# Routing all four groups from turned residuals with softmax on pairs of groups, and making the second norm on GpSimd alone

## The chip, the core and the metric

The kernel runs on one core of a Trainium2 chip. The metric is the device time of one execution in microseconds. TensorE (PE), VectorE (DVE), ScalarE (ACT), GpSimd (POOL) and the DMA queues (most of them issued by SyncE, SP) work side by side and meet at semaphores that the program writes out by hand.

## What is computed

A transformer block with modulation by a condition: attention without a softmax between tokens (linear attention), and then a mixture of 16 experts, each of which takes its 128 best tokens of each batch, beside a shared expert.

```python
# B, N, D = 2, 1024, 128; H = 16 heads; E = 16 experts, F = 256, cap = 128
sa, ca, ga, sb, cb, gb = split(silu(c) @ wmod)          # per batch
h = layernorm(x) * (1 + ca) + sa
x = x + ga * linear_attention(h)                        # relu(q), relu(k), decay
h = layernorm(x) * (1 + cb) + sb                        # the second norm
scores = softmax(h @ gate_w.T)                          # routing, over experts
w, idx = top_k(scores per expert, cap)                  # 128 tokens per expert and batch
out = scatter_add(expert_mlp(h[idx]) * w)
x = x + gb * (out + shared_mlp(h))
```

## The kernel before

The 2048 tokens are 16 tiles of 128, in four groups of four tiles; groups 0 and 1 are batch 0, groups 2 and 3 batch 1. A group of 512 columns is the unit of nearly all work. Each engine has its own list of instructions, written out in the order of the calls in its block; nothing reorders them, so the order of work is the order of the calls, and a wait holds everything behind it on its engine.

*Start.* TensorE runs warm-up matmuls, then the modulation products (`modulations`, L1098) in two parts. Per group, VectorE takes the statistics (`norm_stats`, L700 and L703), ScalarE the square root (`norm_std`, L520), VectorE the reciprocal (`norm_factors`, L709), and the norm `xhat` is made half by GpSimd (`normalise`, L432) and half by VectorE (`normed`, L715). TensorE transposes it (L1117), ScalarE scales and shifts it into `hT` (`modulated`, L538), and TensorE makes key and query of it. The bias of the keys is a small bf16 matmul (L1131) of parts that VectorE prepares in four dependent steps (L740 to L747).

*Attention and residual.* `attend`, `turn_attention` and `project` on TensorE alternate with `divide` on VectorE and `attention_out` on ScalarE. VectorE adds the residual (`residual`, L833) into `xg`, in the order 0, 2, 1, 3.

*Second norm and routing.* Statistics, root and reciprocal as before. For groups 0 and 1 GpSimd makes two tiles of `xhat` and ScalarE the other two (`normalise_b`, which needs the product `shift_b` from VectorE, L722); for groups 2 and 3 GpSimd makes all four. The logits of groups 0 and 1 come from `hT` (`route`, L1209). Those of groups 2 and 3 come from the residual itself, turned by TensorE (`turn_x1`) and copied by ScalarE (`turned_x1`), with a gate matrix that holds the modulation (`route_x1`, L1224); VectorE then multiplies by the reciprocal and adds a row. Softmax runs a group at a time (`soften_in`) and ends by batch (`exponents`, `soften_out`).

*Selection.* TensorE transposes the scores (L1313), and VectorE finds the 128 best of 32 rows with 16 rounds of max and replace (L914, L917), merges, and counts (L938, L940). Beside it TensorE makes the shared expert: 16 gate and up matmuls (`shared_in_up`, w = 0 to 15, L1235), which ScalarE evacuates in pairs (`gelu_s`, `up_s`) and GpSimd multiplies to `hid_s` (L467), with the transposes of groups 2 and 3 of the norm behind w = 3 and w = 5, then six down matmuls (L1239) and matmuls whose result nobody reads (`keep_busy`, L1093). Then comes the matmul of the counts (L1337), which opens the building of the lists, and the 32 pairs of expert and batch up to the end.

## Time and profile before

| | us |
|---|---|
| median of 3 runs | 151.56 (151.1 to 151.7) |
| profiled execution | 151.19 |
| its span | 149.4 |
| TensorE busy in the span | 141.8 (95%) |
| VectorE busy | 102.2 (68%) |
| GpSimd busy | 89.3 (60%) |
| ScalarE busy | 71.3 (48%) |

The span runs from the first to the last instruction of the trace, and 1.8 us of the execution lie around it. All times of steps below are microseconds from the start of the span. A float32 matmul stands as two pieces in the trace (x2), and a TensorE piece in a timeline shows a longer duration than the distance to the next one, since matmuls overlap; in the chain of waits the pieces stand with the time that they add.

### The profile page before, as it was taken

The numbers are of one execution on the slowest core, as the hardware profiler recorded it, in microseconds if no ns is written. First come the engines' busy times: TensorE is split into PE (matmuls) and PEld (weight loads), VectorE is DVE, ScalarE is ACT, GpSimd is POOL, SyncE is SP. The second block draws the span as 40 slices with busy tenths as digits, with TensorE's granted clock in tenths as the row PEclk, the third lists the DMA queues.
The fourth block names the chain that finished last, engine by engine and source line by source line (L and its number), as shares of the span: only waits on it lengthen the run. The fifth ranks groups of instructions, "written<-read, shape, count | busy, mean of one in ns | idle before, by whom it ended". The sixth has DMA issues, their size and how long they took to land.

```text
span 149.4 us, 2761 instructions
## 1 busy us (share of the span) xinstructions
PE 141.8 (95%) x898; PEld 109.1 (73%) x898; DVE 102.2 (68%) x351; ACT 71.3 (48%) x169; POOL 89.3 (60%) x90
## 2 busy tenths in 40 slices
PE   6989999999988999999989999999999999999991
PEld 3657688898744544444459899989899989989860
DVE  2788725999888999989646555746572754657772
ACT  5335232436699765000856445436463634645440
POOL 0454406904799577400777878778878787888000
PEclk9999999999999999999999999999999999999999
DMA  4899500024733200100122666765644766533767
GB/s 104 264 359 403 210 4 0 0 70 120 209 96 80 28 2 0 20 2 4 40 59 59 143 169 143 159 149 131 176 104 98 175 133 153 143 57 35 161 199 221
DMA packets 19507, 17.49 MB, mean 117 GB/s; under 512 B 3731, under 2 KB 16406, under 8 KB 19494
## 3 DMA queue, kind: packets, MB, share of 16 engines
q1 hardware_dynamic: 16416, 14.04, 30.7%
q0 software_dynamic: 2928, 3.29, 13.8%
q8 instruction: 7, 0.11, 0.4%
q14 instruction: 6, 0.05, 0.1%
q10 hardware_dynamic: 150, 0.00, 0.1%
HBM read 13.19 MB, written 4.13 MB: 116 GB/s over the span
## 4 chain that ended last, share of the span: by engine, by line
PE 84%; DVE 8%; ACT 3%; issue 2%; DVEq 0%; ACTq 0%
PE psum L1412 19%; PE psum L1436 12%; PE psum L1425 11%; PE psum L1235 8%; PE psum L1239 4%; PE psum L1133 3%; PE psum L1087 3%; PE psum L1124 2%; PE psum L1146 2%; PE psum L1406 2%; PE psum L1117 2%; PE psum L1093 2%; PE psum L1175 2%; PE psum L1356 1%; PE psum L1209 1%
## 5 line engine op out<-in xcount | busy, mean ns | idle before, releaser
L481 POOL DMA_INDIRECT xe<-xhat_rows,chosen_row x32 | 32.0, 1000 | 18.7 <-DVE chosen_row L988 9.3
L1412 PE MATMUL psum<-xeT,wring 128*128 128x128 f32 x256 | 33.8, 275 | 0.0
L1412 PEld LDWEIGHTS psum<-xeT,wring 128*128 128x128 f32 x256 | 31.2, 192 | 1.4
L1028 DVE TENSOR_TENSOR hid_e<-gelu_e,psum 128x256 f32<-128x256 f32 x32 | 13.5, 421 | 25.7 <-ACT gelu_e L650 25.5
L491 POOL DMA_INDIRECT base_rows<-weighed,chosen_row x13 | 22.1, 1704 | 4.0 <-issue 3.4
L645 ACT ACTIVATE xeT<-psum,mod,scale_b 128x128 f32<-128x128 f32 x32 | 14.6, 456 | 15.9 <-PE psum L1406 15.9
L1425 PE MATMUL psum<-wring,hid_e 128*128 128x128 f32 x128 | 20.6, 284 | 0.0
L650 ACT ACTIVATE gelu_e<-psum 128x256 f32<-128x256 f32 x32 | 12.3, 384 | 13.4 <-PE psum L1412 13.4
L1425 PEld LDWEIGHTS psum<-wring,hid_e 128*128 128x128 f32 x128 | 16.8, 191 | 1.5 <-DVE hid_e L1028 0.6
L1436 PE MATMUL psum<-back,eo_hi 128*128 128x512 f32 x38 | 16.6, 436 | 0.0
L1436 PE MATMUL psum<-back,eo_lo 128*128 128x512 f32 x38 | 15.0, 394 | 0.0
L1235 PE MATMUL psum<-hT,wshared 128*128 128x512 f32 x32 | 14.6, 595 | 0.2 <-ACT gelu_s L619 0.2
L1023 DVE TENSOR_SCALAR back<-iota_sb,chosen_at 128x1024 fp32r<-128x1024 f32 x19 | 14.7, 771 | 0.0
L432 POOL TENSOR_SCALAR xhat<-xg,moments,rstd 128x128 f32<-128x128 f32 x12 | 9.7, 819 | 7.0 <-DVE rstd L709 7.0
L432 POOL TENSOR_SCALAR xhat<-x_sb,moments,rstd 128x128 f32<-128x128 f32 x8 | 6.7, 840 | 9.7 <-DVE rstd L709 9.7
L467 POOL TENSOR_TENSOR hid_s<-gelu_s,up_s 128x512 f32<-128x512 f32 x8 | 10.1, 1270 | 3.3 <-ACT up_s L621 3.3
L634 ACT ACTIVATE sign<-psum,select_sb 128x128 bf16<-128x128 f32 x12 | 4.2, 374 | 12.5 <-PE psum L1356 12.5
L1235 PEld LDWEIGHTS psum<-hT,wshared 128*128 128x128 f32 x32 | 5.7, 190 | 5.8 <-issue 5.2
L1406 PE MATMUL psum<-const_sb,xe 128*128 128x128 f32 x32 | 8.8, 275 | 0.2 <-ACT sign L634 0.2
L659 ACT ACTIVATE eo_hi<-psum,xe 128x128 fp32r<-128x128 f32 x19 | 7.0, 368 | 3.2 <-PE psum L1425 2.3
L449 POOL TENSOR_TENSOR xg<-x_sb,bo_gated 128x512 f32<-128x512 f32 x4 | 5.1, 1304 | 5.4 <-DVE kv_heads L810 5.4
L1037 DVE SCALAR_TENSOR_TENSOR eo_lo<-psum,xe,eo_hi 128x128 fp32r<-128x128 f32 x19 | 6.7, 351 | 1.8 <-ACT eo_hi L659 1.3
(190 smaller groups left out, 253.9 us busy)
## 6 DMA issues: line engine op xcount, KB each, us to landing
wring<-in_wexp SPq DMA_DIRECT2D x16, 384.0 KB, 3.5
x_sb<-in_x SPq DMA_DIRECT2D x4, 256.0 KB, 4.6
base_rows<-xg SPq DMA_DIRECT2D x4, 256.0 KB, 3.2
xhat_rows<-xhat SPq DMA_DIRECT2D x4, 256.0 KB, 2.9
xhat<-base_rows SPq DMA_DIRECT2D x4, 256.0 KB, 3.4
iota_sb<-in_iota SPq DMA_DIRECT2D x1, 512.0 KB, 6.0
xe<-xhat_rows,chosen_row POOLq DMA_INDIRECT x32, 2.9
out_y<-x_sb SPq DMA_DIRECT2D x2, 256.0 KB, 2.5
```

The source lines that it names most:

```text
L432: pool.tensor_scalar(xhat[:, g * GT + t, 0:D], src[:, g * GT + t, :], moments[:, m, 0:1], rstd[:, m:m + 1], op0=ALU.subtract, op1=ALU.mult ...
L481: pool.indirect_dma_start(out=xe[:, i % XSLOTS, :], out_offset=None, in_=xhat_rows[b], in_offset=bass.IndirectOffsetOnAxis(ap=chosen_row[: ...
L491: pool.indirect_dma_start(out=base_rows[b], out_offset=bass.IndirectOffsetOnAxis(ap=chosen_row[:, e, b:b + 1], axis=0), in_=weighed[:, sca ...
L645: act.activation(xeT[:, i % GSLOTS, :], xeT_ps[:, (i % GSLOTS) * P:(i % GSLOTS + 1) * P], ACT.Identity, scale=scale_b[:, b:b + 1], bias=mo ...
L650: act.activation(gelu_e[:, i % GSLOTS, :, :], tiled(gu_ps[i % 2][:, 0:F]), ACT.Gelu).then_inc(gelu_done, 1)
L1023: dve.tensor_scalar(back[:, k % BSLOTS, :], iota_sb[:, :], chosen_at[:, e, b:b + 1], None, op0=ALU.is_equal).then_inc(back_done, 1)
L1028: dve.tensor_tensor(hid_e[:, i % GSLOTS, :, :], gelu_e[:, i % GSLOTS, :, :], tiled(gu_ps[i % 2][:, F:2 * F]), op=ALU.mult).then_inc(hid_do ...
L1235: pe.matmul(tiled(turns[w % 3]), wshared[:, j * P:(j + 1) * P], group(hT, c), start=True, stop=True).then_inc(shared_mm, 1)
L1406: pe.transpose(xeT_ps[:, (i % GSLOTS) * P:(i % GSLOTS + 1) * P], xe[:, i % XSLOTS, 0:D], ident).then_inc(xeT_mm, 1)
L1412: last = pe.matmul(gu_ps[i % 2][:, j * P:(j + 1) * P], wring[:, w_slot(i), j * P:(j + 1) * P], xeT[:, i % GSLOTS, :], start=True, stop=True)
L1425: last = pe.matmul(eo_ps[:, 0:D], hid_e[:, i % GSLOTS, f, :], wring[:, w_slot(i), (2 * FT + f) * P:(2 * FT + f + 1) * P], start=f == 0, st ...
L1436: last = pe.matmul(acc[b * GPB + c], part[:, k % BSLOTS, :], back[:, k % BSLOTS, c * GN:(c + 1) * GN], start=False, stop=ends and part is ...
```

## The change

All four groups are routed from the turned residual, in the order 0 to 3: `route` now takes `x1T` for every group, the modulated gate matrix has one part per batch, and the scores of two groups lie in neighbouring PSUM banks, so that `soften_in` handles a batch with four operations of 128 columns. ScalarE's `normalise_b` and VectorE's `shift_b` are gone, and GpSimd makes all tiles of the second norm; the first product of the shared expert stands in GpSimd's list ahead of group 3's norm. Residuals follow the order 0 to 3. The reciprocals of groups 1 and 2 stand behind all statistics. The start is written in another order on TensorE, ScalarE and VectorE, with two filler matmuls gone (one there, one of 256 columns ahead of the turned residuals), and the matmul of the MoE gate stands behind w = 7 instead of w = 5.

```diff
+        raw_ps = (banks(6), banks(7), banks(2), banks(3))
...
-            return GT if n >= GROUPS + GPB else GT // 2
+            return GT if n >= GROUPS else GT // 2
...
-        SOFTENED = (2, 3, 0, 1)
-
-        RESIDUALS = (0, 2, 1, 3)
-
-        def residuals_until(g):
-            return RESIDUALS.index(g) + 1
+        def x1_place(g):
+            return (g + GPB) % GROUPS
...
-            for n in range(GROUPS, 2 * GROUPS):
+            def hidden_of_shared(c, f):
+                pool.wait_ge(shared_done, 2 * (c * FT + f + 1))
+                pool.tensor_tensor(hid_s[:, c, f, :], gelu_s[:, c % 2, f, :], up_s[:, c % 2, f, :],
+                                   op=ALU.mult).then_inc(shid_done, 1)
+
+            for n in range(GROUPS, 2 * GROUPS - 1):
                 normalise(n, xg)
-
+            hidden_of_shared(0, 0)
+            normalise(2 * GROUPS - 1, xg)
+            hidden_of_shared(0, 1)
             pool.wait_ge(score_done, B)
             pool.tensor_tensor(score_rows[:, :, :], expd[:, :, :], rtotal[:, :].unsqueeze(2).to_broadcast([P, TILES, E]),
                                op=ALU.mult).then_inc(score_rows_done, 1)
-
-            for c in range(GROUPS):
+            for c in range(1, GROUPS):
                 for f in range(FT):
-                    pool.wait_ge(shared_done, 2 * (c * FT + f + 1))
-                    pool.tensor_tensor(hid_s[:, c, f, :], gelu_s[:, c % 2, f, :], up_s[:, c % 2, f, :],
-                                       op=ALU.mult).then_inc(shid_done, 1)
-
-
+                    hidden_of_shared(c, f)
...
             norm_std(0)
+            modulated_a(0)
             norm_std(1)
-            modulated_a(0)
             norm_std(2)
+            modulated_a(1)
+            norm_std(3)
             query(0)
-            modulated_a(1)
             modulated_a(2)
-            norm_std(3)
+            sums_of_keys(0)
             query(1)
-            sums_of_keys(0)
+            scaled_sums(0)
             modulated_a(3)
-            scaled_sums(0)
+            query(2)
             sums_of_keys(1)
             scaled_sums(1)
-            query(2)
             query(3)
...
-                act.wait_ge(x1T_mm, g - GPB + 1)
-                act.activation(group(x1T, g - GPB), tiled(y_ps[g]), ACT.Copy).then_inc(x1T_done, 1)
+                act.wait_ge(x1T_mm, g + 1)
+
+                act.wait_ge(o_mm, x1_place(g) + 1)
+                act.activation(group(x1T, x1_place(g)), tiled(raw_ps[g]), ACT.Copy).then_inc(x1T_done, 1)
...
+            turned_x1(0)
+            norm_std(GROUPS)
             attention_out(2)
-            norm_std(GROUPS)
             attention_out(3)
-            normalise_b(0)
+            norm_std(GROUPS + 1)
+            turned_x1(1)
+            norm_std(GROUPS + 2)
             turned_x1(2)
-            norm_std(GROUPS + 1)
             modulated_b(0)
-            normalise_b(1)
             turned_x1(3)
-            norm_std(GROUPS + 2)
             norm_std(GROUPS + 3)
-            modulated_b(1)
+            exponents(0)
             exponents(1)
-            exponents(0)
...
-                    act.activation(gelu_s[:, c % 2, f, :], turns[(2 * n) % 3], ACT.Gelu).then_inc(shared_done, 1)
+                    act.activation(gelu_s[:, c % 2, f, :], shared_ps[(2 * n) % 3], ACT.Gelu).then_inc(shared_done, 1)
+                    if n == 0:
+                        modulated_b(1)
                     act.wait_ge(shared_mm, 2 * n + 2)
-                    act.activation(up_s[:, c % 2, f, :], turns[(2 * n + 1) % 3], ACT.Copy).then_inc(shared_done, 1)
+                    act.activation(up_s[:, c % 2, f, :], shared_ps[(2 * n + 1) % 3], ACT.Copy).then_inc(shared_done, 1)
                     if (c, f) == (0, FT - 1):
                         modulated_b(2)
                     elif (c, f) == (1, 0):
                         modulated_b(3)
+                    elif (c, f) == (1, FT - 1):
                         act.wait_ge(gb_mm, 1)
                         act.activation(gb_row[:, :, :], tiled(gb_ps[:, 0:B * D]), ACT.Copy).then_inc(gbrow_done, 1)
...
-            normed(0)
...
+            normed(0)
+            dve.wait_ge(mod_mm, 1)
+            dve.tensor_copy(mod[:, MOD_SA * B:(MOD_SA + 1) * B], mod_ps[0][:, MOD_SA * P:MOD_SA * P + B]).then_inc(mod_steps, 1)
+            dve.tensor_scalar_add(scale_a[:, :], mod_ps[0][:, MOD_CA * P:MOD_CA * P + B], 1.0).then_inc(mod_steps, 1)
...
-            dve.wait_ge(mod_mm, 2)
...
+            key(0)
             norm_factors(2)
...
-            key(0)
-            normed(2)
+            dve.wait_ge(mod_mm, 2)
+            dve.tensor_copy(tiled(mod[:, MOD_GA * B:], B), tiled(mod_ps[1])[:, :, 0:B]).then_inc(mod_steps, 1)
+            dve.tensor_scalar_add(scale_b[:, :], mod_ps[1][:, (MOD_CB - MOD_GA) * P:(MOD_CB - MOD_GA) * P + B], 1.0).then_inc(mod_steps, 1)
             dve.wait_ge(x_in[3], 16)
             norm_stats(3, x_sb)
+            normed(2)
...
+            norm_factors(3)
+            key(1)
...
-            def soften_in(g):
...
-
-                    logits = raw_logits[:, g, :, :]
-                    dve.tensor_tensor(raw_logits[:, g - GPB, :, :], tiled(y_ps[g])[:, :, 0:E],
-                                      rstd[:, (GROUPS + g) * GT:(GROUPS + g + 1) * GT].unsqueeze(2).to_broadcast([P, GT, E]),
-                                      op=ALU.mult).then_inc(raw_steps, 1)
-                    dve.wait_ge(raw_steps, 2 * (g - GPB) + 1)
-                    dve.tensor_tensor(logits, raw_logits[:, g - GPB, :, :], gate_shift[:, :].unsqueeze(1).to_broadcast([P, GT, E]),
-                                      op=ALU.add).then_inc(raw_steps, 1)
-                    dve.wait_ge(raw_steps, 2 * (g - GPB) + 2)
-                dve.tensor_reduce(top[:, at], logits, axis=AX_X, op=ALU.max).then_inc(top_done, 1)
-                dve.wait_ge(top_done, nth + 1)
-                dve.tensor_tensor(shifted[:, at, :], logits, top[:, at].unsqueeze(2).to_broadcast([P, GT, E]),
+            def soften_in(b):
+
+                groups, at = slice(b * GPB, (b + 1) * GPB), slice(b * TPB, (b + 1) * TPB)
+                norms = rstd[:, TILES + b * TPB:TILES + (b + 1) * TPB].rearrange("p (g t) -> p g t", t=GT)
+                mine = logits[:, groups, :, :].rearrange("p g t e -> p (g t) e")
+                dve.wait_ge(logit_mm, (b + 1) * GPB)
+                dve.tensor_tensor(raw_logits[:, groups, :, :], raw_pair(b), norms.unsqueeze(3).to_broadcast([P, GPB, GT, E]),
+                                  op=ALU.mult).then_inc(raw_steps, 1)
+                dve.wait_ge(raw_steps, b + 1)
+                dve.tensor_tensor(mine, raw_logits[:, groups, :, :].rearrange("p g t e -> p (g t) e"),
+                                  gate_shift[:, b:b + 1, :].to_broadcast([P, TPB, E]), op=ALU.add).then_inc(logit_done, 1)
+                dve.wait_ge(logit_done, b + 1)
+                dve.tensor_reduce(top[:, at], mine, axis=AX_X, op=ALU.max).then_inc(top_done, 1)
+                dve.wait_ge(top_done, b + 1)
+                dve.tensor_tensor(shifted[:, at, :], mine, top[:, at].unsqueeze(2).to_broadcast([P, TPB, E]),
                                   op=ALU.subtract).then_inc(shift_done, 1)
 
...
-            norm_factors_b(0)
-            residual(2)
+            norm_factors(GROUPS)
             residual(1)
             norm_stats(GROUPS + 1, xg)
+            residual(2)
+            norm_stats(GROUPS + 2, xg)
             residual(3)
-            norm_factors_b(1)
-            norm_stats(GROUPS + 2, xg)
             norm_stats(GROUPS + 3, xg)
+            norm_factors(GROUPS + 1)
             norm_factors(GROUPS + 2)
+            soften_in(0)
             norm_factors(GROUPS + 3)
-            soften_in(2)
-            soften_in(3)
-            soften_in(0)
             soften_in(1)
+            soften_out(0)
             soften_out(1)
-            soften_out(0)
...
+                    pe.wait_ge(att_done, GROUPS)
+                    if n >= GROUPS + 2:
+                        pe.wait_ge(hT_done, n - 1)
                 for t in range(GT):
                     if t == GT // 2 and n < GROUPS:
                         pe.wait_ge(xhat_dve, (n + 1) * GT // 2)
-                    elif t == GT // 2 and n < GROUPS + GPB:
-                        pe.wait_ge(xhat_act, (g + 1) * GT // 2)
...
             def route(g):
-                if g == 0:
-                    pe.wait_ge(attn_in, 16)
-                pe.wait_ge(hT_done, GROUPS + g + 1)
+                pe.wait_ge(x1T_done, g + 1)
                 for t in range(GT):
...
+                    last = pe.matmul(tiled(raw_ps[g][:, t * P:(t + 1) * P], E), x1T[:, x1_place(g) * GT + t, :],
+                                     gate_raw[:, g // GPB:g // GPB + 1, :].to_broadcast([P, P // E, E]), start=True, stop=True)
                 last.then_inc(logit_mm, 1)
...
+            pe.wait_ge(silu_steps, 3)
+            pe.wait_ge(mod_a_in, 16)
+            modulations(0, MOD_SA, MOD_GA)
+            keep_busy(warm_ps, 1, GN // 2)
+            bias_of_keys(0)
             pe.wait_ge(ident_in, 16)
             transposes(0)
-            keep_busy(warm_ps, 1)
-            shift_of_values()
-            pe.wait_ge(bk_steps, 4)
-            pe.wait_ge(wkv_in, 16)
-            key(0)
+            pe.wait_ge(mod_b_in, 16)
+            modulations(1, MOD_GA, MOD_GB + 1)
             pe.wait_ge(wq_in, 16)
             query(0)
+            key(0)
+            shift_of_values()
             transposes(1)
             sum_keys(0)
+            key(1)
             transposes(2)
-            key(1)
             query(1)
+            sum_keys(1)
             key(2)
-            sum_keys(1)
-            spread_gates()
             transposes(3)
             turn_sums(0)
-            sum_keys(2)
+            query(2)
+            spread_gates()
             key(3)
             values_of(0)
-            query(2)
+            sum_keys(2)
             sum_keys(3)
...
+            turn_x1(0)
             project(1)
+            route(0)
+            turn_attention(3)
             project(2)
-            turn_attention(3)
-            keep_busy(warm_ps, 1, GN // 2)
+            project(3)
+            turn_x1(1)
             turn_x1(2)
-            project(3)
             transposes(GROUPS)
-            route_x1(2)
+            route(1)
             turn_x1(3)
+            route(2)
+            route(3)
             pe.wait_ge(shared_in, 16)
             shared_in_up(0)
-            route_x1(3)
+
+            pe.wait_ge(x1_done, 3)
+            shared_in_up(1)
             transposes(GROUPS + 1)
-            route(0)
-            route(1)
-
-            pe.wait_ge(x1_done, residuals_until(1))
-            shared_in_up(1)
-            pe.wait_ge(shift_done, GROUPS)
+
+            pe.wait_ge(raw_steps, B)
             shared_in_up(2)
...
                     transposes(GROUPS + 2)
                 if w == 5:
                     transposes(GROUPS + 3)
+                if w == 7:
                     pe.wait_ge(gbdiag_done, B)
-                    pe.wait_ge(hT_done, GROUPS + 3)
+                    pe.wait_ge(hT_done, 2 * GROUPS)
                     pe.matmul(gb_ps[:, 0:B * D], ones[:, 0:P], gb_diag[:, :, :].rearrange("p b d -> p (b d)"), start=True, stop=True)\
                         .then_inc(gb_mm, 1)
...
+                if c == 0:
+
+                    pe.wait_ge(shared_done, max(w for w in range(2 * FT * GROUPS) if w % 3 == 1) + 1)
```

The start on TensorE, from the first modulation products to the first query and key. L1098 (after: L1079) are modulation products, L1093 (L1074) a filler, L1117 (L1094) transposes of the norm, L1244 (L1221) the shift of the values, L1131 (L1109) the bias, L1133 (L1118) the key, L1124 (L1101) the query. Before:

```order
L1098 MATMUL psum<-silu_c,early_sb 128x128 x2
L1093 MATMUL psum<-ones 128x256
L1098 MATMUL psum<-silu_c,early_sb 128x128 x4
L1117 MATMUL psum<-const_sb,xhat 128x128 x4
L1093 MATMUL psum<-ones 128x512
L1244 MATMUL psum<-wv_shift,ones 128x256
L1131 MATMUL psum<-bk_parts,ones_rows 128x512
L1133 MATMUL psum<-attn_sb,hT 128x128 x4
L1124 MATMUL psum<-hT,attn_sb 128x512
```

And after:

```order
L1079 MATMUL psum<-silu_c,early_sb 128x128 x2
L1074 MATMUL psum<-ones 128x256
L1109 MATMUL psum<-bk_parts,ones_rows 128x512
L1094 MATMUL psum<-const_sb,xhat 128x128 x4
L1079 MATMUL psum<-silu_c,early_sb 128x128 x4
L1101 MATMUL psum<-hT,attn_sb 128x512
L1118 MATMUL psum<-attn_sb,hT 128x128 x4
L1221 MATMUL psum<-wv_shift,ones 128x256
```

The bias moved ahead of the transposes, the second modulation products behind them, and the 512-column filler is gone.

VectorE, from the fourth group of `divide` to the last reciprocal of the second norm; L833 (after: L823) is a residual, L700 and L703 (L695, L698) statistics, L709 (L704) a reciprocal. Before:

```order
L709 RECIPROCAL rstd<-std 128x4
L722 SCALAR_TENSOR_TENSOR shift_b<-moments,rstd 128x4
L833 TENSOR_TENSOR xg<-xg,psum 128x512 x2
L700 BN_STATS stats<-xg 128x6 x4
L703 BN_AGGR moments<-stats 128x2 x4
L833 TENSOR_TENSOR xg<-xg,psum 128x512
L709 RECIPROCAL rstd<-std 128x4
L722 SCALAR_TENSOR_TENSOR shift_b<-moments,rstd 128x4
L700 BN_STATS stats<-xg 128x6 x4
L703 BN_AGGR moments<-stats 128x2 x4
L700 BN_STATS stats<-xg 128x6 x4
L703 BN_AGGR moments<-stats 128x2 x4
```

And after:

```order
L704 RECIPROCAL rstd<-std 128x4
L823 TENSOR_TENSOR xg<-xg,psum 128x512
L695 BN_STATS stats<-xg 128x6 x4
L698 BN_AGGR moments<-stats 128x2 x4
L823 TENSOR_TENSOR xg<-xg,psum 128x512
L695 BN_STATS stats<-xg 128x6 x4
L698 BN_AGGR moments<-stats 128x2 x4
L823 TENSOR_TENSOR xg<-xg,psum 128x512
L695 BN_STATS stats<-xg 128x6 x4
L698 BN_AGGR moments<-stats 128x2 x4
L704 RECIPROCAL rstd<-std 128x4 x2
```

The reciprocal of group 1 stood behind two statistics and ahead of the last two; now it and that of group 2 stand behind all four.

GpSimd, from the diagonal of the MoE gate (`gb_diag`) to the first gather. The 12 tiles of `xhat<-xg` before are two each of groups 0 and 1 and four each of groups 2 and 3. Before:

```order
L456 TENSOR_SCALAR gb_diag<-const_sb,gates 128x128 x2
L432 TENSOR_SCALAR xhat<-xg,moments,rstd 128x128 x12
L461 TENSOR_TENSOR score_rows<-expd,rtotal 128x256
L467 TENSOR_TENSOR hid_s<-gelu_s,up_s 128x512 x8
L499 DMA xe<-xhat_rows,first_row 128x144
```

And after:

```order
L457 TENSOR_SCALAR gb_diag<-const_sb,gates 128x128 x2
L433 TENSOR_SCALAR xhat<-xg,moments,rstd 128x128 x12
L460 TENSOR_TENSOR hid_s<-gelu_s,up_s 128x512
L433 TENSOR_SCALAR xhat<-xg,moments,rstd 128x128 x4
L460 TENSOR_TENSOR hid_s<-gelu_s,up_s 128x512
L469 TENSOR_TENSOR score_rows<-expd,rtotal 128x256
L460 TENSOR_TENSOR hid_s<-gelu_s,up_s 128x512 x6
L502 DMA xe<-xhat_rows,first_row 128x144
```

Now the 12 tiles are those of groups 0 to 2, one product of the shared expert follows, and the four tiles of group 3 come behind it. On TensorE the transposes of group 3's norm stand behind w = 5 as before, with ten shared matmuls behind them.

## Rows read from the trace of the kernel before

**Rows 1.** The page: granted clock of TensorE, in tenths, 40 slices of the span.

```profile
PEclk9999999999999999999999999999999999999999
```

**Rows 2.** The chain of waits, start to attention: start us, us, what.

```profile
1.44 3.78 PE psum L1087 x4
...
9.26 0.77 ACT hT L538
...
10.16 0.37 PE psum L1131
10.53 1.09 PE psum L1133 x8
11.62 0.86 PE psum L1124 x2
...
14.25 0.32 PE psum L1131
...
18.06 0.90 PE psum L1146 x8
...
24.41 0.98 PE psum L1175 x8
```

**Rows 3.** Timeline of the start: start, us, engine, line, operation [idle before <- releaser].

```profile
6.74 0.23 DVE L740 CAST bk_high<-bk_sb 3x128 bf16<-3x128 f32 x1
6.83 1.05 PE L1098 MATMUL psum<-silu_c,early_sb 128*128 128x128 f32 x8
...
7.62 0.34 DVE L747 SCALAR_TENSOR_TENSOR bk_parts<-bk_middle,bk_sb,bk_rest 3x128 bf16<-3x128 bf16 x1
7.72 0.60 PE L1117 MATMUL psum<-const_sb,xhat 128*128 128x128 f32 x4
...
9.05 0.30 ACT L520 ACTIVATE std<-moments,early_sb 128x4 f32<-128x4 f32 x1 [3.67 <-DVE moments L703]
```

**Rows 4.** Timeline of VectorE, second norm, first sort round, last count.

```profile
34.12 1.28 DVE L833 TENSOR_TENSOR xg<-xg,psum 128x512 f32<-128x512 f32 x2
...
37.13 0.17 DVE L709 RECIPROCAL rstd<-std 128x4 f32<-128x4 f32 x1
...
37.42 0.87 DVE L700 BATCH_NORM_STATS2 stats<-xg 128x6 f32<-128x128 f32 x4
...
39.51 0.15 DVE L709 RECIPROCAL rstd<-std 128x4 f32<-128x4 f32 x1
...
45.46 0.43 DVE L914 MAX8 best<-psum 128x8 f32<-128x256 f32 x1 [0.53 <-PE psum L1313]
...
65.94 0.09 DVE L940 DVE_READ_ACCUMULATOR least_up<-psum,least 128x1 f32 x1
```

**Rows 5.** The chain of waits, from softmax to the matmul of the counts.

```profile
43.60 1.28 ACT L619
...
48.90 0.44 PE psum L1117 x4
...
63.50 2.58 PE psum L1093 x6
66.17 0.35 PE psum L1337 x2
```

**Rows 6.** Timeline of TensorE, the projections of groups 1 and 2.

```profile
31.85 2.01 PE L1200 MATMUL psum<-wo_gated,attT 128*128 128x128 f32 x16
```

**Rows 7.** Groups by line and shape, VectorE: busy us, mean ns | idle before.

```profile
L922 DVE TENSOR_TENSOR merged<-best,partner 128x128 f32<-128x128 f32 x1 | 0.3, 292 | 0.0
```

**Rows 8.** Timeline of GpSimd, second norm.

```profile
34.12 1.56 POOL L432 TENSOR_SCALAR xhat<-xg,moments,rstd 128x128 f32<-128x128 f32 x2 [4.46 <-DVE rstd L709]
37.40 1.57 POOL L432 TENSOR_SCALAR xhat<-xg,moments,rstd 128x128 f32<-128x128 f32 x2 [1.72 <-DVE rstd L709]
39.76 6.57 POOL L432 TENSOR_SCALAR xhat<-xg,moments,rstd 128x128 f32<-128x128 f32 x8 [0.79 <-DVE rstd L709]
```

**Rows 9.** GpSimd's instructions of two lines: durations in ns, least/median/most, first and last start.

```profile
L432 POOL TENSOR_SCALAR xhat<-xg,moments,rstd x12: 786/793/924, 34.1 to 45.5; 128x128 f32<-128x128 f32 x12
...
L467 POOL TENSOR_TENSOR hid_s<-gelu_s,up_s x8: 1264/1268/1282, 46.9 to 59.1; 128x512 f32<-128x512 f32 x8
```

152 lines of the change are left out of this document (62 added, 90 removed).

## Prediction

> **How the profile was read.** First the page. TensorE (PE) is busy for almost the whole span and its granted clock stands at 9 tenths or more in all slices [rows 1], so the question is which work of TensorE, or which wait of it, the change moves. Then the chain of waits, which splits the program in three.
>
> From 10.16 us to about 34 us the chain is nearly all TensorE's own pieces, one behind another [rows 2]; the first wait ahead of them is ScalarE's turned norm of group 0 (hT, 9.26 us), and TensorE's bias matmul at 10.16 us waits for it. The timeline of the start shows why hT came so late: its transposes ended at 8.15 us (7.72 + 0.43), but ScalarE had the square root of group 1 ahead of it, which waited for VectorE until 9.05 us [rows 3].
>
> From 34 us to the transposed scores (45 us) VectorE is what is late: it works from residual to residual and through softmax [rows 4]. Behind them VectorE sorts, from 45.46 to its last count at 66.03 us, 20.57 us of its own work [rows 4]. Beside it TensorE has a fixed list: shared expert, down products, three matmuls that only keep it busy; they end at 66.08 us, and the small matmul of the counts starts at 66.17 us [rows 5]. **So TensorE and VectorE arrive together.** Both must come earlier to gain there, and lateness of either is paid in full. Behind 66.17 us nothing is edited; I take those 83 us as they are.
>
> **The start: a gain of 1.2 us.** The key bias parts now come ahead of VectorE's two norm tiles. The four bias steps took 1.2 us (6.74 to 7.96 [rows 3]); with them ahead VectorE's tiles are done at about 7.5 us, when GpSimd's two are too, so the transposes start at about 7.6 instead of 7.72 us. ScalarE takes hT before the next square root: 8.15 instead of 9.26 us. TensorE has moved the four second modulation products into that hole (6.83 to 7.72, 0.89 us [rows 3]) and dropped a 0.86 us filler. Its list from the end of the transposes (8.05 us) through the matmuls that before ended at 18.96 us (18.06 + 0.90) is: modulation 0.89, query 0.86, key 1.09, value shift 0.43 (half of a query), transposes 0.44, sums 0.90, bias and key 1.41, transposes 0.44, query 0.86, sums 0.90, bias and key 1.41. That is 9.63 us, and 17.7 us, against 18.96: **1.25 us earlier** [rows 2, 3, 5]. From there to the first attention matmul the same pieces stand in another order, 5.45 us (18.96 to 24.41); it starts at 23.2 us.
>
> The bounds: VectorE now has key 0, the modulation copies and the statistics of group 3 ahead of the norm tiles of group 2, which I get at 13.75 us against a transpose at 14.1. That leaves 0.35 us; every other feed has as much. If such a feed is 0.7 us later than I have it, 0.6 us of the gain is left; if also the small gaps of TensorE before 17 us close, it is 1.4. I take 1.25, since the durations are all from rows.
>
> For the middle I write times as in the kernel before, and take 1.25 us off at the end; VectorE is then fed at the same distance behind the first attention matmul.
>
> **VectorE from 34 us.** The two shift_b operations go. With the reciprocal of group 1, which moves behind the statistics, one of them filled 37.13 to 37.42 us, 0.29; a reciprocal is followed after 0.20, so the other is worth 0.09 more. The four statistics then end 0.38 us sooner, at 39.15 instead of 39.51 us [rows 4]. Residual 2 waits for project(2), which now has a turn of x1, a routing and a transpose of attention ahead of it: 31.85 [rows 6] + 0.44 + 0.98 + 0.90 + 0.44 + 0.98 (transposes, and 0.98 and 0.90 of the rows for eight pieces [rows 2]) = 35.6 us; VectorE comes for it at 35.7 (34.12 less 0.09, a residual 0.66, statistics 1.07 [rows 4]). Covered, by 0.1 us, and whatever of it is late adds to the reciprocal below. The price is that **the reciprocal of group 1 now comes at 39.15 instead of 37.13 us**, since it stands behind all statistics.
>
> **Softmax.** Twelve operations on 64 columns, 0.25 us apart, become eight on 128 columns, which I put 0.33 us apart (0.29 us of work in the nearest row [rows 7] and the hop): 2.64 instead of about 3 us. The logits of group 3 come at 41.05 us by TensorE's list, ScalarE's table load is over at 41.4; neither is late. VectorE: 39.15, two reciprocals 0.4, softmax in 1.32, reciprocal 0.2, softmax in 1.32, out 1.8 = 44.2, so the scores are transposed at 44.3 instead of 44.99 us. That is 0.7 us for VectorE's arm.
>
> **GpSimd: what is late next.** It makes all four tiles of groups 0 and 1 instead of two, four tiles more, and ScalarE makes none. Group 0: 34.12 to 37.4; TensorE comes for it at 37.3. Group 1 starts 0.26 us behind its reciprocal (as 37.40 stood behind 37.13), at 39.4. From there GpSimd is never idle: eight tiles of groups 1 and 2, 6.57 us [rows 8], to 46.0; one hidden product of the shared expert, 1.27 us [rows 9] (its inputs are ready at 45.95: exponents end at 42.85, table load 1.28 [rows 5], gelu 0.5, hT of group 1 0.7, up 0.6); then the four tiles of group 3, 3.28 us. It ends at 50.5 us, where it ended at 46.33 before (39.76 + 6.57). The transposes of group 3 stand on TensorE behind the sixth shared matmul. TensorE is there at 48.3 us (scores 44.3 to 44.75, one matmul 0.86, group 2's transposes when GpSimd has it at 46.0, 0.44, two matmuls 1.72), waits 2.3 us, and starts them at 50.6 us instead of 48.90. Behind it in the queue stand ten shared matmuls, the gate matmul, six down products and the filler: the same 17.2 us as before (48.90 to 66.1 [rows 5]). ScalarE and GpSimd keep up with them: GpSimd's other seven products (8.9 us) and the score rows end near 60 us, when TensorE begins the down products. SyncE's store of group 3 leaves 4 us later; nothing reads it before the lists, which follow the counts, so 15 us cover it. ScalarE loses four norm tiles and has four copies of x1 instead of two; it is ready at the times above.
>
> **The sum.** Counts matmul: 66.17 + 1.7 (50.6 against 48.90) - 1.25 = 66.6 us. VectorE's arm would be there at 66.03 - 0.7 - 1.25 = 64.1, so it waits 2.5 us, and its gain is lost. Net +0.45 us. The profiled execution took 151.19 us (span 149.4), 0.37 under the median of 151.56; so 151.64, and as a median **152.0 us**.
>
> GpSimd's tile is the soft term. Twelve at the shortest, 0.786 us, give 9.4 us for the twelve and 151.6; twelve at the longest of the norm of xg, 0.924 us, give 11.1 and 153.3 [rows 9]. I use the eight that ran in this very place, 0.82. The Trainium skill, "SBUF — State Buffer", section "SBUF: two separate sides", says that GpSimd and VectorE lock a shared port against each other for a whole instruction, when VectorE reads two SBUF operands. Tiles that differ by 0.14 us agree with some of that; by it the softmax that now lies beside group 1 would cost a few tenths more, which the bound holds.
>
> **Rivals.**
> *The stall is not there, VectorE's arm decides (faster).* It needs the transposes of group 3 at 48.3 us or before, 2.3 us sooner than my 50.6, so tiles of 0.62 us; no row of [rows 9] is so short. But if my schedule of this stretch is wrong and TensorE isn't held, both arms keep their gain: 151.56 - 1.25 - 0.7 = 149.6 us. Chance 0.15.
> *The start gives little.* A feed of group 1 or 2 is late on VectorE, and 0 to 0.6 of the 1.25 us is left: 152.0 + 0.65 to 1.25 = 152.7 to 153.2 us. For it: each of VectorE's reciprocals there moves behind a key. Chance 0.17.
> *The stall slows TensorE (slower).* Its 2.3 us wait is longer than any between 2 and 140 us before. After its first idle stretch four pieces of 512 columns took 3.78 us [rows 2], 0.95 each, against 0.43 for the same pieces at 63.50 us (six in 2.58 [rows 5]), half the speed. I price it as four such pieces, 3.78 - 1.72 = 2.06 us, all on the path: 154.1 us. It decides from the point at which TensorE no longer arrives busy. Against it: the granted clock never fell in this trace [rows 1], also beside waits of half a microsecond. Chance 0.13. The Trainium skill, "TensorE: Matmul & The Clock Gate", section "Part 1: The HAM clock gate", has the idle array at 1.2 GHz and the busy one at 2.4; that is the same factor of two, and no row here shows it for a wait in mid-kernel.
>
> **How the numbers follow.** Forecast 0.55, with its own range 151.3 to 152.9 (tile times); of that 0.40 lies within 0.5% (150.8 to 152.3, about what a measurement of this kernel can tell from no change), 0.12 above, 0.03 below. The late start adds 0.13 above and 0.04 within, the slowed array 0.13 above, the missing stall 0.15 below. So faster 0.18, same 0.44, slower 0.38. The range reaches from 150.7 to 153.4: it leaves out most of the missing stall and the slowed array, 0.25 less what the other cases overlap.
>
> **What would show it.** hT of group 0 near 8.2 us and the first attention matmul near 23.2 (start); the reciprocal of group 1 near 37.9 and GpSimd's last norm tile near 49.2 us; an idle of 2 us or more on TensorE before the transposes of group 3, released by GpSimd; VectorE idle for over 2 us before it reads the counts; the counts matmul at 66.6 us. I am wrong if TensorE has no such idle, or if GpSimd's tiles run below 0.7 or above 0.9 us.

## The result, and the profile after

The changed kernel took **154.0 us** in the median of four executions (152.8 to 155.0), the kernel before beside it 151.4 us (151.1 to 151.7): 1.016 times, 95% interval 1.011 to 1.021. Forecast were 152.0 us and no measurable change, in a range to 153.4. **The prediction was wrong**: the change is a loss of 2.6 us, outside the range. The profiled execution took 153.9 us, its span is 152.0 us (before: 151.19 and 149.4). Here and below the factors and their intervals are computed from the fast executions of both kernels (those within 1.5% of the fastest of their kernel), not from the two medians.

The page of the changed kernel, span, busy time and TensorE's granted clock, answers to [rows 1]:

```profile
span 152.0 us, 2777 instructions
...
PE 143.2 (94%) x902; PEld 110.5 (73%) x902; DVE 103.5 (68%) x345; ACT 70.6 (46%) x167; POOL 91.9 (60%) x94
...
PE   6999999999995899999989999999999999999991
PEclk9999999999999689999999999999999999999999
```

Slice 13 (each is 3.8 us) holds a hole of TensorE that was not there before, and in the two slices behind it the clock is down to 6 and 8 tenths. The chain of waits of the changed kernel, from group 1 of the second norm to the counts, answers to [rows 5]; start us, us, what:

```profile
38.95 6.21 POOL xhat L433 x8
...
45.35 1.27 POOL hid_s L460
46.63 3.11 POOL xhat L433 x4
49.78 0.66 PE psum L1094 x4
50.44 3.14 PE psum L1212 x4
53.58 0.70 PE psum L1308 x2
54.28 6.87 PE psum L1212 x16
...
68.88 0.12 PE psum L1324 x2
```

GpSimd now carries the chain to the transposes of group 3 (L1094, 49.78 us), and TensorE's list behind them to the counts (L1324). The sixteen shared matmuls at 54.28 us take 0.43 each, the four at 50.44 took 0.79 each: about half speed. TensorE in windows of 1 us; columns: window, its length in us, us busy (pieces), granted clock, DMA share, GB/s:

```profile
49.00:50.00 1.00, 0.22 (x2) 1.00 0.00 0
50.00:51.00 1.00, 1.00 (x6) 0.80 0.32 94
51.00:52.00 1.00, 1.00 (x3) 0.50 0.57 169
52.00:53.00 1.00, 1.00 (x2) 0.50 0.47 54
53.00:54.00 1.00, 1.00 (x3) 0.50 0.70 77
54.00:55.00 1.00, 1.00 (x5) 1.00 0.00 0
```

0.50 is the lower of the two levels, 1.2 GHz. The first pieces after the idle still ran at the full clock; then it was at half for 3.3 to 3.4 us (from 50.6 to 54.0), which is also what takes the mean of the span to 0.989. The timelines, TensorE (first attention matmul, hole), then GpSimd, then VectorE; start, us, engine, line, operation [idle before <- releaser]:

```profile
23.62 1.15 PE L1160 MATMUL psum<-kv_heads,qT 128*128 128x144 f32 x8
...
45.72 1.88 PE L1212 MATMUL psum<-hT,wshared 128*128 128x512 f32 x4
49.78 0.66 PE L1094 MATMUL psum<-const_sb,xhat 128*128 128x128 f32 x4 [2.19 <-POOL xhat L433]
```

```profile
38.95 6.21 POOL L433 TENSOR_SCALAR xhat<-xg,moments,rstd 128x128 f32<-128x128 f32 x8 [2.37 <-DVE rstd L704]
45.35 1.28 POOL L460 TENSOR_TENSOR hid_s<-gelu_s,up_s 128x512 f32<-128x512 f32 x1 [0.18 <-ACT up_s L615]
```

```profile
38.71 0.36 DVE L704 RECIPROCAL rstd<-std 128x4 f32<-128x4 f32 x2
...
44.07 0.43 DVE L895 MAX8 best<-psum 128x8 f32<-128x256 f32 x1 [0.53 <-PE psum L1296]
...
60.37 1.17 DVE L908 TENSOR_TENSOR merged<-merged 128x64 f32<-128x64 f32 x1
...
62.11 1.17 DVE L908 TENSOR_TENSOR merged<-merged 128x64 f32<-128x64 f32 x1
...
66.44 0.09 DVE L921 DVE_READ_ACCUMULATOR least_up<-psum,least 128x1 f32 x1
...
69.25 0.16 DVE L927 COPY ahead_of<-psum 128x1 f32<-128x1 f32 x1 [2.12 <-PE psum L1325]
```

**The account.** The counts matmul comes at 68.88 instead of 66.17 us, 2.71 later; the span grew by 2.6. The first attention matmul starts at 23.62 instead of 24.25 us in the same view (24.41 in the chain of waits [rows 2]): -0.63. From there to the transposes of group 3 the path became 1.51 us longer (they start at 49.78 instead of 48.90 [rows 5], so 0.88 later, in spite of the start). From the transposes to the counts 19.10 us instead of 17.27: +1.83. The sum is -0.63 + 1.51 + 1.83 = +2.71. It is good to two or three tenths, because a view shows a piece that follows another a little apart from one that starts fresh: VectorE reads the counts only 2.47 us later (69.25 instead of 66.78).

Not all of the 1.83 is the clock. In three runs below the clock stayed up behind the same transposes, and the stretch to the counts, with the same matmuls in it, took 17.40 us in the chain of waits (49.89 to 67.29, 48.51 to 65.91, and 49.91 to 66.45 with 0.86 for the matmul that stands ahead there). So the clock cost 19.10 - 17.40 = 1.70 us; the other 0.13 has to do with which pieces start fresh.

### The profile page after: what moved, and what is told of

The parts are those of the page before. It is cut to its first block, busy times and chain, and to the rows that moved or that the text cites. A ratio compares the mean times of both kernels' runs of the same rounds, so it can differ in the third digit from the quotient of the medians.

```text
span 152.0 us, 2777 instructions
## 1 busy us (share of the span) xinstructions
PE 143.2 (94%) x902; PEld 110.5 (73%) x902; DVE 103.5 (68%) x345; ACT 70.6 (46%) x167; POOL 91.9 (60%) x94
## 4 chain that ended last, share of the span: by engine, by line
PE 61%; POOL 13%; issue 12%; DVE 8%; DMA 2%; ACT 2%; DVEq 0%; POOLq 0%; ACTq 0%
PE psum L1399 19%; PE psum L1423 11%; PE psum L1412 11%; POOL xhat L433 9%; PE psum L1212 7%; PE psum L1216 4%; POOL xg L450 3%; PE psum L1393 2%; PE psum L1074 2%; DMA early_sb<-in_early 2%; DVE stats L695 2%; PE psum L1343 1%; DVE passed L958 1%; POOL hid_s L460 1%; PE psum L1094 1%
## 5 line engine op out<-in xcount | busy, mean ns | idle before, releaser
L433 POOL TENSOR_SCALAR xhat<-xg,moments,rstd 128x128 f32<-128x128 f32 x16 | 12.4, 793 | 6.8 <-DVE rstd L704 6.8
L1212 PE MATMUL psum<-hT,wshared 128*128 128x512 f32 x32 | 16.2, 644 | 0.2 <-ACT gelu_s L611 0.2
```

Source lines behind the costliest of these rows:

```text
L433: pool.tensor_scalar(xhat[:, g * GT + t, 0:D], src[:, g * GT + t, :], moments[:, m, 0:1], rstd[:, m:m + 1], op0=ALU.subtract, op1=ALU.mult ...
L1212: pe.matmul(tiled(shared_ps[w % 3]), wshared[:, j * P:(j + 1) * P], group(hT, c), start=True, stop=True).then_inc(shared_mm, 1)
```

## The experiments

The theory after the first look: the wait of 2.19 us on GpSimd costs twice, once by itself and once by the slower clock behind it. The rivals: the half speed belongs to something else in the new kernel (DMA traffic, the new order), or another edit (the bias steps, the new start) ate the gain. Medians of the kernel before are from the same chip as the run; the twelve runs were made on three chips. In each series some executions, of the kernel before too, took some 1.3 us more. Three of the profiled executions (the filled wait, the early reciprocal, the product behind the norm) held one late gather of the experts near 130 us, far behind the edits: TensorE waited 1.27, 1.19 and 0.81 us for it.

**The wait filled.** Idle replaced by spare matmuls, nothing else:

```diff
                 if w == 5:
+                    keep_busy(warm_ps, 2)
+                    keep_busy(warm_ps, 1, GN // 2)
                     transposes(GROUPS + 3)
```

> The kernel after, with five pieces of reading-free matmuls (2.15 us, columns of ones into a bank that nobody reads) put on TensorE ahead of the transposes of group 3, where it sat idle for 2.19 us. The transposes cannot start earlier than before, since GpSimd hands its tile over at 49.7 us. Theory (the idle stretch lowers TensorE's clock, which costs 1.83 us between the transposes and the matmul of the counts): the granted clock is 1.00 everywhere, the transposes start at 49.8 us, the matmul of the counts near 67.1 us instead of 68.9, and the time is 152.1 us in every run, without the spread of 152.8 to 155.0. Rival (the clock falls for another reason, for example the number of columns that this order issues over a longer stretch, or the end of the transposes): clock 0.98 to 0.99 again and 153 to 155 us.

TensorE's timeline of this run:

```profile
47.54 2.31 PE L1074 MATMUL psum<-ones 128*128 128x512 f32 x6
49.89 0.66 PE L1094 MATMUL psum<-const_sb,xhat 128*128 128x128 f32 x4
50.38 1.88 PE L1212 MATMUL psum<-hT,wshared 128*128 128x512 f32 x4
```

One of its windows, and the counts in its chain of waits:

```profile
51.00:52.00 1.00, 1.00 (x3) 1.00 0.71 200
```

```profile
67.29 0.12 PE psum L1326 x2
```

The transposes start as late as in the changed kernel, but the four shared matmuls take 1.88 instead of 3.31 us, the granted clock stands at 1.00 in every window from 48 to 56 us, and the counts come at 67.29 instead of 68.88 us. The DMA traffic beside them was as in the changed kernel, the order was the same; only the idle was gone, and with it the half clock. The time missed its forecast of 152.1 us: the median was 153.4 us (152.3 to 153.9; before: 151.8), 1.007 times (1.002 to 1.011). The profiled execution, 153.66 us, has the late gather of 1.27 us in it and would have been at 152.4 without; that the same holds for the others, which have mean clocks of 0.995 to 1.000 but for one with 0.989, no trace shows. By the times alone this run could not be told from the changed kernel; the trace decides.

**The turn moved behind work that is ready.** The transposes of group 3 go behind nine of the shared matmuls instead of six, with the users of their results moved along:

```diff
-                if w == 5:
+                if w == 8:
                     transposes(GROUPS + 3)
-                if w == 7:
+                if w == 10:
                     pe.wait_ge(gbdiag_done, B)
```

> The kernel after, with the transposes of group 3 behind w = 8 instead of w = 5 on TensorE (the gate matmul behind w = 10, and ScalarE's two readers moved to match). GpSimd's list is untouched. Theory (the wait for GpSimd is what the change cost, and the start and the softmax did gain): no idle, clock 1.00, TensorE reaches the matmul of the counts at 64.7 us (68.88 less 2.34 for the wait and 1.83 for the clock), VectorE its last count at 64.65; span about 147.9, time 149.7 us, about 1% below the kernel before. Rival (GpSimd's lateness is paid anyway, by ScalarE or the down products that then wait): 151 to 152 us.

TensorE's timeline of this run, from the two shared matmuls ahead of group 2 on:

```profile
45.69 4.46 PE L1212 MATMUL psum<-hT,wshared 128*128 128x512 f32 x10
49.98 0.60 PE L1094 MATMUL psum<-const_sb,xhat 128*128 128x128 f32 x4
```

No idle, counts at 64.75 us, **150.2 us** in the median of four (150.1 to 150.4; before: 151.8), 0.987 times (0.979 to 0.995). GpSimd's last tile was no sooner (49.70 against 49.73 us); only the place where TensorE asks for it moved. So all of the loss, and the gain that it hid, hung on this one wait.

**One matmul later only.** The same edit with `w == 6` and `w == 8`.

> The changed kernel with one more shared-expert matmul ahead of the transposes of group 3 (0.86 us of the 2.19 us wait is filled with work that stands in the list anyway). Theory (the length of the idle decides whether TensorE's granted clock falls): an idle of 1.3 us is left, transposes near 49.8 us. If 1.3 us is enough for the clock to fall, the next pieces run at half speed for 3 us as in the changed kernel, the counts matmul comes near 67.9 us and the time is near 153.1 us. If it is not enough (0.74 us was not, 2.19 was), the counts matmul comes at 49.8 + 17.27 - 0.86 = 66.2 us and the time is 151.3 us. Rival (the clock falls by something else that happens near 50 us, whatever the idle): half speed again, and 153 us or more.

```profile
49.91 0.66 PE L1094 MATMUL psum<-const_sb,xhat 128*128 128x128 f32 x4 [1.33 <-POOL xhat L433]
50.40 1.88 PE L1212 MATMUL psum<-hT,wshared 128*128 128x512 f32 x4
```

An idle of 1.33 us, and in the profiled execution the full clock behind it; counts at 66.45 us, 151.6 us in the median (before: 151.4), 1.002 times (0.999 to 1.005). Three of the twelve executions had a mean clock of 0.989 and took 152.7 to 153.1 us; the other nine 151.3 to 151.8. Whether it was this idle that lowered the clock in those three no trace shows.

**The idle alone, in the kernel before.** Six spare tiles on GpSimd ahead of its norm of group 3:

```diff
+        gb_spare = sb("gb_spare", [P, 6, D])
...
             for n in range(GROUPS, 2 * GROUPS):
+                if n == 2 * GROUPS - 1:
+                    for s in range(6):
+                        pool.tensor_scalar(gb_spare[:, s, :], ident, moments[:, GROUPS * GT, 0:1], rstd[:, GROUPS * GT:GROUPS * GT + 1],
+                                           op0=ALU.subtract, op1=ALU.mult)
                 normalise(n, xg)
```

> The kernel before, with nothing of the change, and six spare tiles of 128x128 on GpSimd (4.7 us, into memory that nobody reads) ahead of its norm of group 3. That norm then ends near 51.0 us instead of 46.3, and TensorE, which reaches the transposes at 48.7 us, idles about 2.3 us as in the kernel after. Theory (such an idle alone lowers the clock behind it): granted clock 0.98 to 0.99, double durations for two to four microseconds behind the idle, time 151.4 + 2.3 + 1 to 2.5 = 154.7 to 156.2 us, with a spread of over 1 us. Rival (something else in the change lowers it, the filler matmuls that it drops or its order): clock 1.00 and 153.7 us.

TensorE's timeline, and its windows:

```profile
51.00 0.66 PE L1122 MATMUL psum<-const_sb,xhat 128*128 128x128 f32 x4 [2.14 <-POOL xhat L433]
```

```profile
51.00:52.00 1.00, 1.00 (x7) 1.00 0.09 29
52.00:53.00 1.00, 1.00 (x3) 0.59 0.92 245
53.00:54.00 1.00, 1.00 (x2) 0.50 0.90 109
...
55.00:56.00 1.00, 1.00 (x3) 0.71 0.00 0
```

An idle of 2.14 us in the old kernel lowers the clock in the same way, and at the same price: in the chain of waits the twenty shared matmuls behind it took 10.28 instead of 8.58 us, 1.70 more. Median 154.75 us (153.3 to 155.1; before: 151.4), 1.020 times (1.014 to 1.026); two of the four executions had a mean clock below 0.99. The rival that it is something of the new kernel falls.

**What makes GpSimd late.** Two edits could: the reciprocal of group 1 that moved behind the statistics, and the hidden product of the shared expert that stands ahead of the last norm. Each undone alone, then both. The first:

```diff
             residual(2)
+            norm_factors(GROUPS + 1)
             norm_stats(GROUPS + 2, xg)
             residual(3)
             norm_stats(GROUPS + 3, xg)
-            norm_factors(GROUPS + 1)
```

> The kernel after, with the reciprocal of group 1 back between residual 2 and the statistics of group 2. This was the step of the prediction that made GpSimd late. If it is what holds GpSimd: tiles of group 1 from 36.6 instead of 38.95 us, group 3's norm ready 2.3 us sooner at 47.4, no idle on TensorE, 150 us. Theory now: the hidden product ahead of group 3's norm waits for ScalarE's up_s, which came at 45.3 us, so GpSimd idles there for 2.3 us instead and group 3's norm still ends at 49.7: the same 153 to 155 us as the kernel after.

GpSimd's timeline of this run:

```profile
33.51 9.36 POOL L433 TENSOR_SCALAR xhat<-xg,moments,rstd 128x128 f32<-128x128 f32 x12 [4.44 <-DVE rstd L704]
45.38 1.27 POOL L460 TENSOR_TENSOR hid_s<-gelu_s,up_s 128x512 f32<-128x512 f32 x1 [2.52 <-ACT up_s L615]
```

GpSimd had its first twelve tiles done 2.3 us sooner and gave all of it back: the product waits for ScalarE's copy (up_s), which comes when it came before. The transposes start at 49.83 us behind an idle of 2.28 us, and the median of all ten is 154.1 us (152.1 to 155.2; before: 151.8). The factor, 1.007 (1.002 to 1.013), rests on the six below 154.6 us. The four left out had mean clocks of 0.988 and 0.989, so it leaves out much of what is asked about and understates the loss. The second:

```diff
-            hidden_of_shared(0, 0)
             normalise(2 * GROUPS - 1, xg)
+            hidden_of_shared(0, 0)
             hidden_of_shared(0, 1)
```

> The kernel after, with the first hidden product of the shared expert behind the norm of group 3 on GpSimd, as it stood before. Theory: the norm of group 3 ends at 45.17 + 3.11 = 48.3 us instead of 49.7, TensorE idles 0.8 us instead of 2.19, and that is too little to lower its clock: matmul of the counts at 48.35 + 17.2 = 65.6, time 150.6 us. Rival (any idle of this size lowers the clock): the same place at 67 us and 152 to 153 us.

Transposes at 48.51 us after an idle of 0.74, full clock in the profiled execution (two of the ten had a mean of 0.989), counts at 65.91 us; 151.2 us in the median (before: 151.8), 0.995 times (0.991 to 0.999).

> The kernel after, with both edits at once that delayed GpSimd undone: the reciprocal of group 1 back between residual 2 and the statistics of group 2, and the first hidden product behind the norm of group 3. One alone left 153 to 155 us (the reciprocal) and the other 0.74 us of idle (the product). Theory: GpSimd works through from 33.5 to 46 us (sixteen tiles of 0.78), no idle on TensorE, both arms at the matmul of the counts near 64.7 us: 150.2 us, as with the later turn. Rival (GpSimd's tiles, all of them, are too many anyway): an idle is left and 151 us.

No idle at all, transposes at 47.40 us, counts at 64.82; 150.7 us (before: 151.4), 0.993 times (0.989 to 0.997), single executions from 150.0 to 151.3. The median is 0.5 us above the 150.2 expected, though the span of the profiled execution is 148.2 us, no longer than with the later turn: 2.9 us of that execution lie outside the span, where it was 1.8 or 1.9. Why, no trace shows. The product in front is the edit that makes the stall; the reciprocal matters only once the product is out of the way.

**The start.** With the later turn underneath, so that the start isn't hidden, all three engines got the order of before back (but for the bias matmul of group 0, which stays ahead of TensorE's wait for hT):

> The kernel with the turn of group 3 behind w = 8 (150.2 us, no idle), and the start of all three engines back in the order of the kernel before. Theory (the new start gains 0.6 us, not the 1.25 of the prediction; the first attention matmul is at 23.8 us with it and 24.4 without): 150.2 + 0.6 = 150.8 us, first attention matmul at 24.4. Rival (the new start gains nothing that lasts, and all gain is from softmax and the residual order): 150.2 us. If the prediction's 1.25 were right it would be 151.45.

The first attention matmul came at 24.50 us against 23.60 with the new order, 0.9 later, and the counts at 65.67 instead of 64.75 us; the median was 150.6 against 150.2 us, on another chip, and the profiled execution 150.88 against 150.27. The gain is there, but the start of this run flatters it: with the old order VectorE came to the bias steps 0.4 us later than in the kernel before, and the transposes of group 0 started at 8.20 instead of 7.72 us [rows 3]. Then the key bias alone, its steps back behind VectorE's tiles:

```diff
-            dve.wait_ge(bk_in, 16)
-            dve.tensor_copy(bk_high[:, :], bk_sb[:, 0:D]).then_inc(bk_steps, 1)
...
             normed(0)
             dve.wait_ge(mod_mm, 1)
...
+            dve.wait_ge(bk_in, 16)
+            dve.tensor_copy(bk_high[:, :], bk_sb[:, 0:D]).then_inc(bk_steps, 1)
...
-            bias_of_keys(0)
             pe.wait_ge(ident_in, 16)
             transposes(0)
...
             query(0)
+            bias_of_keys(0)
             key(0)
```

> The kernel with the turn of group 3 behind w = 8 (150.2 us), and of the new start only the bias taken back: VectorE's four bias steps behind its two norm tiles, the bias matmul right ahead of key 0. It asks how much of the missing 0.6 us came from the bias steps, which took 1.40 us beside GpSimd's tiles instead of 1.2 and held the transposes until 7.74 us. Theory: the transposes start at 7.55, hT at 8.25 instead of 8.43, but the bias matmul (0.32 us) is back on the path: within 0.2 us of 150.2. If the bias steps are what ate the gain: 149.6.

The first attention matmul came at 24.07 us, 0.47 later than 23.60, and the time was 150.6 us against 150.2, twice the 0.2 us that I had allowed. Having the bias in front is itself worth 0.4 us, and it hardly holds up the transposes: they start at 7.64 us with it and at 7.63 without, when GpSimd's two tiles are there. Last, the bias matmuls of groups 1 to 3 ahead of their wait for hT:

```diff
-                pe.wait_ge(hT_done, g + 1)
                 if g:
                     bias_of_keys(g)
-                else:
+                pe.wait_ge(hT_done, g + 1)
+                if not g:
                     pe.wait_ge(wkv_in, 16)
```

> As the kernel with the later transposes (150.2 us), but the bias matmul of the keys of groups 1 to 3 is issued ahead of the wait for hT instead of behind it. Theory of the short start (the bias of group 1, held for hT, costs what stands between the sums and it, 13.29 - 13.10 = 0.2 us, and 0.3 us of bias then hides in the wait): first attention matmul at 23.3 to 23.4 us instead of 23.60, and 149.9 to 150.1 us. Rival (TensorE's list itself is the bound and the sums end when hT is there): 23.6 us and 150.2 us, no change.

The attention matmul came at 23.65 us, the time was 150.2 us: nothing. The theory fell, the rival holds: when the sums of group 0 end (13.3 us), hT of group 1 is there, and TensorE's list itself is the bound.

**Later turn and product behind the norm together.**

> Transposes of group 3 behind nine shared matmuls, and the first hidden product behind GpSimd's last norm. Theory (with no idle left on TensorE, VectorE's arm decides): the product's place is of no account, counts matmul at 64.7 us, 150.2 us. Rival (GpSimd still sets something): half a microsecond either way, 149.7 or 150.7 us.

150.1 us in the median of twelve (before: 151.4), 0.991 times (0.988 to 0.994), counts at 64.84 us. Once TensorE doesn't wait, the product's place is of no account.

**The changed kernel once more**, on the chip of the runs "one matmul later", "bias ahead of hT" and "both together".

> The changed kernel once more, beside the others on one chip. Theory: an idle of 2.2 us ahead of the transposes of group 3, and most executions near 154 us with a granted clock of 0.98 to 0.99; an execution whose clock stays at 1.000 takes near 152.8 us or less (153.9 less 1.83 is 152.1). Rival (the first measurement was of an unlucky chip): all near 152 us.

TensorE's timeline and one window:

```profile
49.77 0.66 PE L1094 MATMUL psum<-const_sb,xhat 128*128 128x128 f32 x4 [2.18 <-POOL xhat L433]
50.26 3.56 PE L1212 MATMUL psum<-hT,wshared 128*128 128x512 f32 x4
```

```profile
51.00:52.00 1.00, 1.00 (x3) 0.50 0.56 165
```

153.2 us in the median (152.2 to 155.0), 1.011 times (1.007 to 1.015). The twelve fall in two groups by their mean granted clock:

| changed kernel, mean clock of the execution | executions | us |
|---|---|---|
| 1.000, twelve of this run | 6 | 152.21 to 152.69, median 152.6 |
| 0.982 to 0.989, twelve of this run | 6 | 153.76 to 154.97, median 154.1 |
| 1.000, first measurement | 1 | 152.8 |
| 0.982 to 0.989, first measurement | 3 | 153.9 to 155.03 |

So the same program runs with a lowered mean clock in nine of sixteen executions and without in seven. The mean does not say where the clock fell. 0.987 to 0.989, in seven executions, is what the fall behind this wait makes in the profiled ones (0.989), and none of the 78 executions of the kernel before beside these runs shows it. A mean of 0.982 or 0.983 stands in eleven of those 78 too (152.5 to 153.9 us), so the two executions at 0.982 may have had another fall. The fall behind the wait came in seven to nine of sixteen. The step between the two groups is 1.6 us by the medians, and 1.70 by the chains of waits.

## Why the prediction was wrong

- **The start, 1.25 us: right in sign, half the size (0.63).** Three things ate it. I took the end of the old list (18.96 us) from the chain, and the timeline has 18.79: 0.17. The four bias steps, now beside GpSimd's tiles, took 1.48 us (5.75 to 7.23) instead of 1.2, and their matmul stands ahead of the transposes, which started at 7.67, not 7.6; hT followed at 8.43, not 8.15. And TensorE waited for hT of group 0 (query at 9.35, the work ahead of it done at 9.05 us) and for key 0 (sums at 12.20, the transposes ahead of them done at 12.05): 0.45 us in two holes where my list had none. The rows are in the timelines of VectorE and TensorE below. The bias in front alone is worth 0.4 us.
- **Softmax, 0.7 us: right.** The operations stand 0.32 to 0.33 us apart and the first sort round comes at 44.07 us, 44.70 with the start's 0.63 put back, against 45.46 [rows 4]: 0.76. That softmax would cost a few tenths more beside GpSimd's tiles did not come about (last section).
- **The reciprocal and GpSimd's list: right in result.** Forecast 39.15 us in the frame of before, measured 38.71 + 0.63 = 39.34. Tiles 0.78 us apart instead of 0.82; one took 787 to 797 ns, the short end of [rows 9]. The idle was 2.19 us (forecast 2.3), the transposes at 49.78 + 0.63 = 50.41 (forecast 50.6). That it came so near is in part luck: the twelve tiles took 0.5 us less than forecast, but group 1 started 0.2 us later, and the product waited 0.2 us for ScalarE's up_s. And I spoke of the reciprocal as the price; undoing it alone gave nothing.
- **"Behind it the same 17.2 us as before": the step that failed.** It took 19.10, of which the clock is 1.70. The forecast took TensorE's speed behind the wait as unchanged. I had the fall as the rival "the stall slows TensorE", at 2.06 us and 154.1 us, and gave it 0.13; it came in about half of the executions (seven to nine of sixteen). Its price was some 0.4 us too high (1.70, or 1.6 by medians). What I put against it, that the clock had not fallen beside waits of half a microsecond [rows 1], says nothing about a wait of 2.2 us. The row that resembled it, half speed behind the first idle stretch [rows 2], spoke for it, though not surely: the recorded clock stands at 1.00 from 1 to 6 us, over those slow pieces, so these rows don't show that it was the clock there. The Trainium skill, "TensorE: Matmul & The Clock Gate", section "Part 1: The HAM clock gate", has the idle array at the lower level of 1.2 GHz; by the rows above the trace agrees, in the middle of a kernel too.
- **VectorE's arm, 64.1 us with a wait of 2.5: it came at 66.5 and waited 2.12.** 0.62 of the lateness is the start, 1.9 are two merges that GpSimd held up (last section). TensorE was later still, so this cost nothing.
- **The sum.** With the first two terms at their real size and the clock left alone, 151.19 - 0.63 + 1.51 + 0.13 = 152.2 for the profiled one, 152.6 as a median: the seven executions whose clock stayed up took 152.2 to 152.8. With 1.70 for the clock it is the 153.9 measured. Against the 151.64 forecast for the profiled one, the start is 0.62 of the miss, the clock 1.70, and the shorter wait gave 0.2 back. The mechanism up to the wait was right; what the wait does to TensorE was not. The range ended at 153.4 because I left the clock case out of it, which a chance near one half would have forbidden.

The start of the changed kernel, VectorE and then TensorE, answers to [rows 3]:

```profile
5.75 0.21 DVE L734 CAST bk_high<-bk_sb 3x128 bf16<-3x128 f32 x1
...
6.77 0.46 DVE L741 SCALAR_TENSOR_TENSOR bk_parts<-bk_middle,bk_sb,bk_rest 3x128 bf16<-3x128 bf16 x1
```

```profile
7.67 0.66 PE L1094 MATMUL psum<-const_sb,xhat 128*128 128x128 f32 x4
8.16 1.06 PE L1079 MATMUL psum<-silu_c,early_sb 128*128 128x128 f32 x8
9.35 1.10 PE L1101 MATMUL psum<-hT,attn_sb 128*128 128x512 f32 x2
...
11.61 0.60 PE L1094 MATMUL psum<-const_sb,xhat 128*128 128x128 f32 x4
12.20 1.16 PE L1131 MATMUL psum<-xhat,k_sb 128*128 128x129 f32 x8
```

## What to carry to other kernels

When an engine's queue gets a new wait of 2 us or so in the middle of dense TensorE work, price the pieces behind it at half clock too, and give that case a chance near one half, not a remote one. Ask first whether work that is ready stands behind the waiting instruction: moving three matmuls ahead of it turned 153 to 154 us into 150 here, without making the late engine any faster. And an undone part that gives nothing back (the reciprocal) may only be hidden by a second cause on the same engine (the product that waits for ScalarE), so undo them together as well.

## What the runs showed of the hardware

An idle of 2.2 us lowers TensorE's granted clock to 0.50 for some 3.3 us in some executions of one and the same program and not in others, and the first pieces behind it still run at full speed. An idle of 0.74 us and one of 1.33 us left it up in their profiled executions. The mean clocks of the other executions suggest that the shorter ones lower it too, more rarely; which stretch was slow in them no trace shows:

| idle ahead of the transposes of group 3, profiled | executions with a mean clock of 0.987 to 0.989 |
|---|---|
| none (kernel before, on the three chips) | 0 of 78 |
| none (later turn and the five other runs without the wait) | 0 of 51 |
| filled with spare matmuls | 1 of 10 |
| 0.74 us (product behind the norm) | 2 of 10 |
| 1.33 us (one matmul later) | 3 of 12 |
| 2.2 to 2.3 us (changed kernel, early reciprocal) | 12 of 26, and 3 with 0.982 |

**Two of VectorE's merges took 1.17 us instead of 0.23**, at 60.37 and 62.11 us above. GpSimd's timeline of the changed kernel shows what ran there:

```profile
60.14 1.32 POOL L460 TENSOR_TENSOR hid_s<-gelu_s,up_s 128x512 f32<-128x512 f32 x1 [0.45 <-ACT up_s L615]
61.86 1.34 POOL L460 TENSOR_TENSOR hid_s<-gelu_s,up_s 128x512 f32<-128x512 f32 x1 [0.40 <-ACT up_s L615]
```

Each long merge began 0.2 us behind a hidden product and ended with it (60.37 + 1.17 = 61.54; 60.14 + 1.32 = 61.46). The sort rounds beside earlier products were not held. In the kernel before the last product started at 59.06 us, ahead of the merges, and in the run with the later turn the products were done by 59.0 us; neither shows a long merge. This is what the Trainium skill, "SBUF — State Buffer", section "SBUF: two separate sides", says of GpSimd and a VectorE operation with two SBUF inputs, one blocking the other for a whole instruction. The trace agrees for these merges and products, but not everywhere: a step of softmax with two SBUF inputs ran beside GpSimd's norm tiles, which read SBUF without a gap from 38.95 to 45.16 us, and was not held.

```profile
40.07 0.29 DVE L839 TENSOR_TENSOR shifted<-logits,top 128x128 f32<-128x128 f32 x1
```

It is the lateness of the products that makes the clash, and the slower clock is only a part of that. With the wait filled, at full clock, the last product still ran into a merge (GpSimd, then VectorE):

```profile
60.27 1.28 POOL L460 TENSOR_TENSOR hid_s<-gelu_s,up_s 128x512 f32<-128x512 f32 x1 [0.44 <-ACT up_s L615]
```

```profile
60.46 1.17 DVE L908 TENSOR_TENSOR merged<-merged 128x64 f32<-128x64 f32 x1
```

So the wait put off the products far enough for one merge to be held, the slower clock for a second, and VectorE lost 1.9 us in the changed kernel, hidden only because TensorE was later still.
